# Spreading the row-maximum pieces and the normalising steps over an attention group in another pattern

## The chip, the cores and the metric

The kernel runs on one core of a Trainium2 chip. Its engines are TensorE (PE, with its weight loads PEld), VectorE (DVE), ScalarE (ACT), GpSimd (POOL) and SyncE (SP, which issues most transfers). The metric is the device time of one execution in microseconds; the time before is the median of three runs.

## The reference

Input is x of 2 batches, 2048 tokens, 256 channels, in float32. After a layer norm, an attention with 16 heads of 16 channels and a token-mixing feed-forward block are added to x. The attention is unusual in its mask: scores of keys after the query are set to 0 before the softmax, not to minus infinity, so that they still count.

```python
qkv = jnp.einsum('btd,ed->bte', x, w_in)
att = jnp.einsum('bhqd,bhkd->bhqk', q, k) / np.sqrt(HEAD_DIM)
att = jnp.where(causal, att, 0.0)
att = jax.nn.softmax(att, axis=-1)
out = jnp.einsum('bhqk,bhkd->bhqd', att, v)
...
xr = mu_r * x + (1.0 - mu_r) * x_prev
xk = mu_k * x + (1.0 - mu_k) * x_prev
r = jax.nn.sigmoid(jnp.einsum('btc,dc->btd', xr, W_r))
k_act = jnp.square(jax.nn.relu(jnp.einsum('btc,dc->btd', xk, W_k)))
out = r * jnp.einsum('btc,dc->btd', k_act, W_v)
...
x = x + attn(xn) + ffn(xn)
```

## The kernel before

A token stage (some 233 us) computes layer norm, q, k, v and the feed-forward part for eight chunks of 512 tokens, and stores q, k and v. Then the attention stage runs eight groups of four heads, two batches of four groups.

In a group, chunk u (0 to 3) of 512 queries is worked against key tiles kt of 128 keys, 4(u+1) of them, since later keys are masked. That makes 4 + 8 + 12 + 16 = 40 steps (u, kt). The last four key tiles of a chunk lie on the diagonal: their scores are only 512, 384, 256 and 128 queries wide. A step has four heads (`at` 0 to 3): TensorE computes one score tile each (`score_tile`, L1148) into a ring of three PSUM banks (`SRING`), ScalarE takes the exponential (L1015) into `probs`, GpSimd masks diagonal blocks (L962), and at the end of the step TensorE weighs the values with the probabilities of two steps earlier (`weigh_values`, L1162). In the middle of a step `between_scores` puts what comes only in some: the weight of masked keys in key tile 1 (L1173), value sums (L1137, L1138) in four steps of chunk 3, turned shifts (L1127) in four steps, and output tiles (L1193) in the last group.

The exponential needs the maximum of each row beforehand. It is computed from scores of its own, in 80 pieces a group. A piece is 128 queries of two heads against up to 512 keys: two matmuls (`score_piece`, L296), and for a diagonal piece four narrow mask matmuls (L303), then one reduction on VectorE (`reduce_piece`, L313), which reads both heads' banks: 1024, 768, 512 or 256 elements. The pieces have a ring of `MRING` = 2: piece f waits at L292 until piece f-2 has been reduced. Pieces of chunk u serve the shifts of chunk u; when a chunk's last piece is reduced, three small operations (`max_step`, L321 to L328) close its maximum.

The order is written out by hand. `SPREAD` says which pieces stand at (u, kt, half); half 0 is between head 0 and head 1, half 1 between head 2 and head 3. Before, there is one piece at each of the 80 places, beginning with piece 0 at the step `AHEAD_FROM` (counted over the 40 steps), from where on the pieces belong to the next group (`ahead`). Pieces that have no group ahead of them, the first `HEAD_START`, are done in the token stage. The last group has no pieces from `AHEAD_FROM` on. TensorE and VectorE walk through the same order.

When a chunk is done, ScalarE copies its outputs (`keep_sums`, L1002, in key tile 1 of the next chunk), and VectorE normalises them in four operations (`norm_step`): transposition (L1053), reciprocal (L1056), multiplication (L1059), transposition (L1064). Each stands on VectorE's queue behind a certain score slot `hs` = 4 kt + head.

## Time and profile before

| | |
|---|---|
| median of 3 runs | 1135.79 us (1134.45 to 1137.37) |
| profiled execution | 1134.45 us, span 1132.6 us |
| TensorE busy | 1074.3 us (95%) |
| VectorE busy | 842.6 us (74%) |
| ScalarE busy | 713.9 us (63%) |
| GpSimd busy | 387.2 us (34%) |
| mean granted TensorE clock | 0.987 |

Ends of matmuls are modelled, and two matmuls in different rows of the array overlap, so TensorE's busy time is no measure of its load. More can be read from where each instruction starts and what it waited for. A step's length is taken here from the start of its first score matmul to the start of the next step's.

### The profile page before, as it was taken

To read this page: it belongs to the slowest core of one execution; us is meant where nothing else is said; L and a number is where in the kernel's file an instruction comes from. 1 tells how busy PE (TensorE), PEld (TensorE's weight loads), DVE (VectorE), ACT (ScalarE), POOL (GpSimd) and SP (SyncE) were. 2 spreads that over 40 slices of the span, in tenths; PEclk is the share of its full clock that TensorE was granted. 3 is DMA by queue.
4 is the path that set the end of the run, shared out by engine and by line. 5 is a ranking of instruction groups with operands and counts; after the bars stand their busy time and mean duration, and the time that the engine had idled before them with its cause. 6 is when DMAs were issued, how large, how long until landed. Compare 5 with 4: busy or idle time off the path is not lost.

```text
span 1132.6 us, 21912 instructions
## 1 busy us (share of the span) xinstructions
PE 1074.3 (95%) x8192; PEld 541.1 (48%) x8192; DVE 842.6 (74%) x1153; ACT 713.9 (63%) x1519; POOL 387.2 (34%) x945
## 2 busy tenths in 40 slices
PE   5999998979999999999989999999999989999998
PEld 3655554544544454444444444444444434444445
DVE  5567687658779877988778879878987878789222
ACT  2433333257777777777767776777777667777672
POOL 3211111354314441444134414442532433244301
PEclk9999999979999999999989999999999989999999
DMA  3586744383007300920190019002800460002033
GB/s 130 170 272 177 214 149 149 130 108 66 8 7 93 72 3 7 112 54 3 19 130 22 4 19 125 28 7 36 126 7 6 58 104 7 6 2 85 26 97 117
DMA packets 53390, 83.61 MB, mean 74 GB/s; under 512 B 6308, under 2 KB 36260, under 8 KB 49572
## 3 DMA queue, kind: packets, MB, share of 16 engines
q1 hardware_dynamic: 52132, 78.01, 33.2%
q0 software_dynamic: 1152, 4.19, 1.2%
q8 instruction: 65, 1.06, 0.4%
q14 instruction: 41, 0.34, 0.1%
HBM read 43.78 MB, written 33.55 MB: 68 GB/s over the span
## 4 chain that ended last, share of the span: by engine, by line
PE 60%; DVE 12%; ACT 3%; issue 3%; DMA 0%; SPq 0%; ACTq 0%; DVEq 0%
PE ps_o L1162 21%; PE ps_s L1148 20%; DVE part_max L313 11%; PE ps_m L296 7%; ACT probs L1015 3%; PE ps_o L1173 2%; PE ps_m L303 2%; PE ps_m L1193 2%; PE ps_s L1137 2%; PE ps_s L1138 1%; PE ps_s L1127 1%; DVE normed L1064 1%; DVE turned L1059 0%; DMA attn_t<-normed 0%; DVE shift L325 0%
## 5 line engine op out<-in xcount | busy, mean ns | idle before, releaser
L1015 ACT ACTIVATE probs<-ps_s 128x512 f32<-128x512 f32 (+3 forms) x1280 | 599.8, 536 | 236.5 <-PE ps_s L1148 233.1
L313 DVE TENSOR_REDUCE part_max<-ps_m 128x2 f32<-128x1024 f32 (+2 forms) x594 | 616.7, 1060 | 151.5 <-PE ps_m L296 112.5
L1148 PE MATMUL ps_s<-q_op,k_op 50*128 50x512 f32 (+3 forms) x1280 | 445.0, 427 | 16.6 <-PEq L346 5.5
L296 PE MATMUL ps_m<-k_op,q_op 48*128 48x512 f32 (+3 forms) x1188 | 353.1, 417 | 15.0 <-DVE part_max L313 10.9
L1148 PEld LDWEIGHTS ps_s<-q_op,k_op 50*128 50x128 f32 x1280 | 209.2, 187 | 315.5 <-ACT probs L1015 214.8
L962 POOL TENSOR_SCALAR_AFFINE_SELECT probs<-probs 128x128 f32<-128x128 f32 x512 | 145.9, 294 | 478.3 <-ACT probs L1015 470.2
L1162 PE MATMUL ps_o<-probs,v_sb 128*32 128x512 f32 (+3 forms) x2560 | 302.8, 544 | 1.5 <-issue 1.5
L296 PEld LDWEIGHTS ps_m<-k_op,q_op 48*128 48x128 f32 x1188 | 167.3, 187 | 43.6 <-DVE part_max L313 37.0
L928 POOL TENSOR_TENSOR diag_weight<-ident,masked_weight 128x256 f32<-128x256 f32 x256 | 150.7, 625 | 45.6 <-ACT masked_weight L981 45.6
L303 PE MATMUL ps_m<-mask,pick 64*128 64x128 bf16 (+1 forms) x932 | 95.6, 210 | 0.0
L1162 PEld LDWEIGHTS ps_o<-probs,v_sb 128*32 128x32 f32 x2560 | 50.9, 108 | 74.2 <-issue 39.5
L313 DVE TENSOR_REDUCE part_max<-ps_pieces 128x2 f32<-128x1024 f32 (+3 forms) x46 | 46.6, 1013 | 35.1 <-PE ps_pieces L303 18.4
L702 PE MATMUL ps_qk<-xn_t,w_in_sb 128*128 128x512 f32 x128 | 62.8, 621 | 1.9 <-issue 1.4
L634 ACT ACTIVATE parts<-ps_qk 128x512 fp32r<-128x512 f32 x32 | 19.1, 598 | 70.8 <-PE ps_qk L702 70.8
L494 POOL TENSOR_TENSOR k_act<-k_act 128x1024 f32<-128x1024 f32 x8 | 15.3, 1911 | 122.9 <-ACT k_act L666 122.9
L303 PEld LDWEIGHTS ps_m<-mask,pick 64*128 64x128 bf16 x932 | 46.1, 96 | 10.1 <-issue 2.5
L286 POOL TENSOR_TENSOR after<-after,v_sb 128x64 f32<-128x64 f32 x120 | 39.7, 331 | 8.8
L499 POOL TENSOR_TENSOR ffn<-ffn,x_in 128x512 f32<-128x512 f32 x16 | 21.5, 1346 | 51.3 <-DVE ffn L567 51.3
L702 PEld LDWEIGHTS ps_qk<-xn_t,w_in_sb 128*128 128x128 f32 x128 | 23.4, 195 | 24.9 <-issue 23.8
L1173 PE MATMUL ps_o<-diag_weight,v_after 128*32 128x128 f32 x1024 | 34.6, 276 | 0.0
L1193 PE MATMUL ps_m<-w_out_sb,attn_t 128*128 128x256 f32 x128 | 33.5, 397 | 0.5 <-DMA attn_t<-normed 0.5
L1173 PEld LDWEIGHTS ps_o<-diag_weight,v_after 128*32 128x32 f32 x1024 | 26.1, 109 | 11.3 <-POOL diag_weight L928 7.7
(81 smaller groups left out, 720.8 us busy)
## 6 DMA issues: line engine op xcount, KB each, us to landing
parts_d<-parts SPq DMA_DIRECT2D x32, 512.0 KB, 4.7
q_op<-parts_d SPq DMA_DIRECT2D x42, 256.0 KB, 13.7
k_op<-parts_d SPq DMA_DIRECT2D x42, 256.0 KB, 15.6
vpad_d<-v_pad SPq DMA_DIRECT2D x32, 256.0 KB, 3.4
v_sb<-vpad_d SPq DMA_DIRECT2D x8, 1024.0 KB, 11.2
x_in<-x SPq DMA_DIRECT2D x8, 512.0 KB, 5.1
ffn_d<-ffn SPq DMA_DIRECT2D x8, 512.0 KB, 3.2
attn_t<-normed SPq DMA_DIRECT2D x128, 32.0 KB, 2.0
```

The source lines that it names most:

```text
L286: pool.tensor_tensor(self.after[:, j], self.after[:, j + 1], values[:, j + 1, :, 0:HD], ALU.add).then_inc(self.after_ready, 1)
L296: last = pe.matmul(ps_m[:, f % ring * 2 + e, 0:width], self.q_op[rows, p, j, q0:q0 + P], self.k_op[rows, p, j, pc * CH:pc * CH + width], s ...
L303: last = pe.matmul(ps_m[:, f % ring * 2 + e, s * P + k * HALF:width], self.pick16[half, k], self.mask16[half, k, k * HALF:P], start=False, ...
L313: dve.tensor_reduce(both, ps_m[:, bank:bank + 2, 0:width], AX_X, ALU.max).then_inc(self.piece_reduced, 1)
L702: last = pe.matmul(ps_qk[:, j % 2], w_in_sb[:, cc, j * P:(j + 1) * P], xn_t[:, cc, 1:CH + 1], start=(cc == 0), stop=(cc == CC - 1))
L928: pool.tensor_tensor(diag_weight[:, u % 2, some], ident[:].unsqueeze(1).broadcast_to([P, GH * SUB // DIAGS, P]), masked_weight[:, u, some] ...
L962: pool.affine_select(out=blk, in_=blk, compare_op=ALU.is_ge, fill=0.0, base=0, pattern=[[1, P]], channel_multiplier=-1).then_inc(probs_mas ...
L1015: act.activation(probs[:, slot % PRING, 0:width], ps_s[:, bank_of("scores", slot, first, last), 0:width], ACT.Exp).then_inc(probs_ready, 1)
L1148: pe.matmul(ps_s[:, bank_of("scores", slot, first, last), 0:CH - q0], k_op[rows, p, h % 2, kt * P:(kt + 1) * P], q_op[rows, p, h % 2, u * ...
L1162: last = pe.matmul(ps_o[h * HW:(h + 1) * HW, q0:CH], v_sb[:, p, kt, h * HW:(h + 1) * HW], probs[:, ((KT0[u] + kt) * GH + at) % PRING, 0:CH ...
L1173: last = pe.matmul(ps_o[h * HW:(h + 1) * HW, s * P:(s + 1) * P], v_after[:, p, u * SUB + s, h * HW:(h + 1) * HW], diag_weight[:, u % 2, h ...
L1193: last = pe.matmul(ps_m[:, k % MBANKS, 0:C], attn_t[:, b * CC + cc, c * CH + t * P:c * CH + (t + 1) * P], w_out_sb[:, cc], start=(cc == 0) ...
```

## The change

`SPREAD` is made in another way. Each of the 80 places gets a room of 512 plus twice the score width of its step; each piece gets a load of 64 plus its width in keys. The pieces are laid along the places in proportion, each by the middle of its load. So a place can hold none, one or two pieces. `AHEAD_FROM` goes from 17 to 19, that is from step (2,5) to (2,7). The four normalising operations follow each other every two slots instead of every four, at `hs` = 9, 11, 13, 15, so that all lie in key tiles 2 and 3 of a chunk; the case in which they ran on into the next chunk is gone.

```diff
-AHEAD_FROM = 17
+AHEAD_FROM = 19
...
-    return {halves[(AHEAD_FROM * HALVES + f) % PIECES]: [f] for f in range(PIECES)}
+    halves = halves[AHEAD_FROM * HALVES:] + halves[:AHEAD_FROM * HALVES]
+    room = [CH + 2 * (CH - first_query(u, kt)) for u, kt, _ in halves]
+    load = [P // 2 + piece(f)[4] for f in range(PIECES)]
+    behind = [sum(load[:f]) + load[f] // 2 for f in range(PIECES)]
+    until = [sum(room[:k + 1]) for k in range(len(halves))]
+    at = [next(k for k in range(len(halves)) if behind[f] * until[-1] < until[k] * sum(load)) for f in range(PIECES)]
+    return {where: [f for f in range(PIECES) if at[f] == k] for k, where in enumerate(halves)}
...
-                        for back, since in ((1, hs), (2, hs + key_tiles(u - 1) * GH)):
-                            k, between = divmod(since - NORM_AT, GH)
-                            if 0 <= k < NORM_STEPS and not between and u - back >= -1 and not (first and u < back):
-
-                                norm_step(k, unit_of(i, p, u - back), (u - back) % 2, unit_of(i, p, u - back) // 2)
+                        norm, between = divmod(hs - NORM_AT, HALVES)
+                        if 0 <= norm < NORM_STEPS and not between and not (first and u == 0):
+
+                            norm_step(norm, unit_of(i, p, u - 1), (u - 1) % 2,
+                                      G * (NCH // 2) + (u - 1) // 2)
```

By the code, these steps get other than one piece at each place (widths of the pieces in keys; before, each step had one and one):

| step | first place | second place |
|---|---|---|
| (0,0) | 384, 512 | 512 |
| (0,1) | none | 512 |
| (0,2), (0,3), (1,6), (1,7) | 512 | none |
| (1,0) | 512, 128 | 512 |
| (2,1) | 128, 512 | 512 |
| (2,7) | 128, 256 | 384 |
| (2,8) | 512, 128 | 256 |
| (2,11), (3,11), (3,14), (3,15) | 512 | none |
| (3,0) | 256 | 512, 384 |
| (3,3) | 512 | 256, 512 |
| (3,8) | 256, 512 | none |
| (3,9) | 512, 384 | 512 |
| (3,12) | 512, 128 | 512 |

The head start in the token stage goes from 46 to 44 pieces.

TensorE in step (1,0) of the second group, before: the rows from the first score (`ps_s`) to the value matmuls (`ps_o`); `ps_m` is a piece.

```order
L1148 MATMUL ps_s<-q_op,k_op 128x512
L296 MATMUL ps_m<-k_op,q_op 128x512 x2
L1148 MATMUL ps_s<-q_op,k_op 128x512 x2
L296 MATMUL ps_m<-k_op,q_op 128x256 x2
L303 MATMUL ps_m<-mask,pick 128x128 x2
L303 MATMUL ps_m<-mask,pick 128x64 x2
L1148 MATMUL ps_s<-q_op,k_op 128x512
L1162 MATMUL ps_o<-probs,v_sb 32x256 x4
```

The same step of the changed kernel:

```order
L1154 MATMUL ps_s<-q_op,k_op 128x512
L302 MATMUL ps_m<-k_op,q_op 128x512 x2
L302 MATMUL ps_m<-k_op,q_op 128x128 x2
L309 MATMUL ps_m<-mask,pick 128x128 x2
L309 MATMUL ps_m<-mask,pick 128x64 x2
L1154 MATMUL ps_s<-q_op,k_op 128x512 x2
L302 MATMUL ps_m<-k_op,q_op 128x512 x2
L1154 MATMUL ps_s<-q_op,k_op 128x512
L1168 MATMUL ps_o<-probs,v_sb 32x256 x4
```

Two pieces now stand ahead of the second score, and a third ahead of the fourth.

VectorE's queue at one normalisation of a later chunk, before: `part_max` is a reduction of a piece, `turned` and `normed` belong to the normalisation.

```order
L1053 STREAM_TRANSPOSE turned<-sums 128x512
L313 TENSOR_REDUCE part_max<-ps_m 128x2 x2
L1056 RECIPROCAL inv_denom<-turned 128x16
L313 TENSOR_REDUCE part_max<-ps_m 128x2 x2
L1059 TENSOR_TENSOR turned<-turned,inv_denom 128x16x16
```

The changed kernel:

```order
L1059 STREAM_TRANSPOSE turned<-sums 128x512
L319 TENSOR_REDUCE part_max<-ps_m 128x2
L1062 RECIPROCAL inv_denom<-turned 128x16
L319 TENSOR_REDUCE part_max<-ps_m 128x2
L1065 TENSOR_TENSOR turned<-turned,inv_denom 128x16x16
```

One reduction instead of two now stands between two normalising operations.

## Rows read from the trace of the kernel before

**Rows 1.** Waits of TensorE's weight loads, 785 to 893: engine, line, releaser; us, times, longest.
```profile
PEld ps_m L296 <- DVE part_max L313: 5.2, 12, 0.9
```

**Rows 2.** Windows over two groups and two shorter stretches: length, busy time of engines, clock.
```profile
core 0: us, PE busy (x) PEld busy (x) DVE busy (x) ACT busy (x) POOL busy (x), PEclk, DMA share, GB/s
...
785.30:893.20 107.90, 105.11 (x932) 50.13 (x928) 89.91 (x109) 79.32 (x176) 41.84 (x112) 1.00 0.31 46
893.20:1006.10 112.90, 107.83 (x932) 51.12 (x928) 90.23 (x109) 80.06 (x176) 41.87 (x112) 0.97 0.30 44
...
581.90:588.70 6.80, 6.80 (x35) 3.23 (x31) 3.06 (x4) 4.36 (x10) 0.00 (x0) 0.50 1.02 117
...
802.20:809.00 6.80, 6.75 (x49) 2.63 (x48) 5.90 (x8) 5.37 (x11) 0.95 (x4) 1.00 0.98 112
```

**Rows 3.** Groups by shape, whole run: count, busy us, mean ns, idle before.
```profile
L313 DVE TENSOR_REDUCE part_max<-ps_m 128x2 f32<-128x1024 f32 x420 | 503.9, 1217 | 122.0 <-PE ps_m L296 112.5 <-PE ps_m L303 5.0
...
L313 DVE TENSOR_REDUCE part_max<-ps_m 128x2 f32<-128x768 f32 x58 | 54.9, 947 | 17.1 <-PE ps_m L303 17.1
...
L313 DVE TENSOR_REDUCE part_max<-ps_m 128x2 f32<-128x512 f32 x58 | 39.4, 679 | 4.2 <-PE ps_m L303 3.4
...
L1053 DVE STREAM_TRANSPOSE turned<-sums 128x512 f32<-128x512 f32 x32 | 22.4, 701 | 4.8 <-ACT sums L1002 4.8
...
L1059 DVE TENSOR_TENSOR turned<-turned,inv_denom 128x256 f32<-128x256 f32 x32 | 14.9, 467 | 0.0
```

**Rows 4.** Timeline of step (3,11): start us, us, engine, line, operation.
```profile
880.84 0.50 PE L1148 MATMUL ps_s<-q_op,k_op 50*128 50x512 f32 x1
...
881.18 0.62 PE L1148 MATMUL ps_s<-q_op,k_op 50*128 50x512 f32 x2
...
881.44 2.07 ACT L1015 ACTIVATE probs<-ps_s 128x512 f32<-128x512 f32 x4 [0.56 <-PE ps_s L1148]
881.61 2.36 DVE L313 TENSOR_REDUCE part_max<-ps_m 128x2 f32<-128x1024 f32 x2 [0.58 <-PE ps_m L296]
882.09 0.18 PEld L1148 LDWEIGHTS ps_s<-q_op,k_op 50*128 50x128 f32 x1 [0.48 <-ACT probs L1015]
...
882.51 1.06 PE L1162 MATMUL ps_o<-probs,v_sb 128*32 128x512 f32 x8
883.51 0.18 PEld L1148 LDWEIGHTS ps_s<-q_op,k_op 50*128 50x128 f32 x1 [0.84 <-ACT probs L1015]
```

**Rows 5.** Timeline of TensorE in step (1,6), which starts at 811.31.
```profile
812.57 0.33 PE L296 MATMUL ps_m<-k_op,q_op 48*128 48x128 f32 x2 [0.54 <-DVE part_max L313]
...
813.13 1.06 PE L1162 MATMUL ps_o<-probs,v_sb 128*32 128x512 f32 x8
```

**Rows 6.** Windows, one step each: (0,0), (1,0), (1,6), (2,0), (2,7), (2,8), (2,10), (2,11), (3,0), (3,3), (3,15).
```profile
785.34:787.58 2.24, 2.24 (x24) 1.13 (x21) 2.14 (x3) 1.65 (x4) 0.65 (x3) 1.00 1.16 176
794.61:797.19 2.58, 2.25 (x24) 1.13 (x20) 2.58 (x4) 1.99 (x4) 2.58 (x6) 1.00 0.99 111
811.31:814.12 2.81, 2.27 (x24) 0.99 (x20) 2.67 (x4) 1.32 (x4) 1.24 (x5) 1.00 0.82 123
815.91:818.47 2.56, 2.27 (x25) 1.14 (x22) 2.56 (x4) 1.97 (x4) 2.56 (x6) 1.00 0.43 152
...
834.87:837.53 2.66, 2.62 (x28) 1.27 (x25) 1.36 (x3) 2.07 (x4) 0.00 (x0) 1.00 0.05 12
837.53:840.69 3.16, 3.16 (x32) 1.69 (x29) 1.94 (x2) 2.56 (x6) 0.86 (x3) 1.00 0.01 3
843.13:845.36 2.23, 2.23 (x26) 1.15 (x22) 1.58 (x3) 1.24 (x4) 1.33 (x5) 1.00 0.00 0
845.36:847.14 1.78, 1.78 (x24) 1.09 (x20) 1.39 (x2) 0.97 (x4) 0.92 (x4) 1.00 0.00 0
847.14:849.55 2.41, 2.39 (x24) 1.16 (x20) 2.41 (x4) 1.79 (x4) 2.41 (x6) 1.00 0.02 7
855.80:858.96 3.16, 3.16 (x29) 1.30 (x25) 2.25 (x3) 2.56 (x6) 1.30 (x3) 1.00 0.00 0
...
891.13:893.24 2.11, 2.06 (x25) 1.10 (x22) 2.11 (x3) 1.00 (x4) 1.07 (x4) 1.00 0.00 0
```

## The prediction

> **What bounds the kernel now.** I read the waits first, then the time of a whole head group, then single steps. A "step (u, kt)" is query chunk u against key tile kt: four score matmuls, four exponentials, the value matmuls of two steps earlier, and two places (before the second and before the fourth score) where pieces of the row maxima are put. A group of four heads has 40 steps and 80 pieces, so now there is one piece at each place.
>
> In the waits of one group, TensorE's weight loads stand 5.2 us behind VectorE's reduction of pieces, in 12 places [rows 1]. That is all that a better spread of the pieces could win in a group that lasts 107.9 us in which VectorE is busy 89.9 [rows 2]; a gap in the weight load also overlaps running matmuls, so less than that is really lost.
>
> What sets the length of a full step is a loop, not an engine [rows 4]. In step (3,11) the first score starts at 880.84, its exponential at 881.44 (0.60 later), the fourth score at 882.09, held by that exponential because there are three score banks. The value matmuls follow at 882.51 (0.42) and the next step at 883.51 (1.00), in all 2.67. The two pieces lie in the 1.25 us between first and fourth score, and cost nothing as long as they are issued by about 0.9. The first piece is ready for VectorE 0.77 after the step's start (881.61), and its reduction takes 1.22 [rows 3, 4], so it is over 1.99 after the start. The ring is two pieces deep: piece f waits until piece f-2 is reduced. With one piece at each place, f-2 was issued a full step earlier, and this is nearly always over in time.
>
> Where it is not, steps are short and pieces wide. Step (1,6) has a piece that waits until 812.57, 1.26 after the start, and the fourth score can only come behind it [rows 5]. It lasts 2.81, against 2.23 of step (2,10) with the same score width [rows 6]. So a late piece lengthens its step one for one. Step (3,15) has 2.11 against 1.78 of (2,11), step (1,0) 2.58 and step (2,0) 2.56 against 2.24 of (0,0), which has the same widths of scores and values and step (3,0) 2.41 against the same 2.24; a full step like (2,7) has 2.66 [rows 6].
>
> **The change part by part.** It removes no instruction of the steady groups and adds none. It moves pieces and the four normalising operations.
>
> Gains: the narrow steps lose a piece. (1,6) and (3,15) get one in the first place only: 0.58 and 0.33. (2,0) keeps two pieces, but (1,7) before it now has one, so VectorE arrives free: 0.32. That is 1.2 us in a group [rows 6]. Steps such as (0,3) or (3,6), where VectorE is a little behind, may add two tenths; I take 1.4.
>
> Costs: 80 pieces still have to go into 40 steps, so the places that lost one are paid by steps with three. Where the first place holds X and Y and the second Z, Z is the piece two behind X, of the same step. It has to wait until X is reduced, half a step after X was issued. For an X of 1024 elements over the two banks and a free VectorE that is 0.77 + 1.22 = 1.99, plus 0.05 for the signal (the score at 882.09 starts this much after the end of its exponential of 0.60): Z is issued 2.04 after the start instead of before 0.9. The fourth score follows 0.34 behind a full unmasked piece (as 881.18 follows 880.84), then 0.42 to the value matmuls and 1.00 for them [rows 4]. The step lasts 3.80 instead of 2.66. In order of the steps, the change of length against before:
> - (0,0), X of 768 (reduction 0.95 [rows 3], ready some 0.70): Z at 1.70, then 0.76, then 0.57 for narrower value matmuls (1.00 less the 0.43 by which (0,0) is below 2.67): 3.03 against 2.24, +0.79.
> - (1,0): three pieces again, and here the normalisation is in VectorE's way. All four operations now stand in key tiles 2 and 3 of each chunk; before, they were spread over four key tiles. The piece of (0,3) is reduced 1.99 into a step of 1.8, that is 0.2 into (1,0); then the multiplication 0.47 and a transposition 0.70 [rows 3]; X starts at 1.37 and ends at 2.59, Z goes at 2.64: 2.64 + 0.76 + 0.57 = 3.97 against 2.58, +1.39.
> - (2,1): the second piece of the first place waits for the second of (2,0), about 0.55 later than it would go: +0.55.
> - (2,7): X of 256, but behind it the last pieces of the group before and three small operations of their maximum; Z goes near 1.5: +0.6.
> - (2,8): X of 1024, +0.6 against 3.16 (the step has transpositions that hide part).
> - (3,0): the pair is in the second place, and its second waits for an X of 512: Z at 1.45, 2.82 against 2.41, +0.4.
> - (3,3): the same with an X of 1024: 3.80 against 3.16, +0.65.
> - (3,9): X is reduced behind the value-sum matmuls of this step, no wait; 0.23 for one more piece on TensorE.
> - (3,12): the plain case, 3.80 against 2.66, +1.14.
> - (3,8) also has two pieces at the first place but none at the second: no wait.
> - The crowded normalisation in key tiles 2 and 3 adds 1.17 to a VectorE with two full pieces at chunks 1 and 2, with slack of some 0.3 in a full step: a late piece in the step after each, some 0.05 to 0.3; I take 0.1 in all.
>
> That is 6.4 lost and 1.4 won: 5.0 us more in a steady group. Six groups make 30. In the first group the opening steps are longer for other reasons, which hides (0,0): 4.2. The last group has no pieces for a following one, so only steps up to (2,6) count: 0.79 + 1.39 + 0.55 + 0.1 less 0.58 and 0.32, 1.9. The token stage before does 44 pieces instead of 46: between nothing and two reductions of 1.22 [rows 3], I take 1.0 off. Sum 30 + 4.2 + 1.9 - 1.0 = 35. The profiled execution took 1134.45 us (span 1132.6) and gives 1169.6; on the median of 1135.79 it is 1171. I say 1170.
>
> Bounds of what no row shows, a step with three pieces. From below: the third piece costs nothing beyond the loop, for the exponentials wait as well; then only the gains remain, 1.4 in each of eight groups, 11 less. From above: every one of the eight costly steps pays a full reduction of 1.22 beyond my terms for a VectorE that is further behind, 8 x 1.22 more a group; against this, VectorE has 18 us free in a group [rows 2]. I keep near the middle, since [rows 5] show such a wait as it is.
>
> **The rivals.**
> - Balance wins, the other side: faster. VectorE's work is laid in proportion to each step's room, and the waits of [rows 1] go. That needs Z not to wait, or to wait under cover of the exponential of the first score. The point that decides: X must be reduced by 0.9 into the step. Only the narrowest X comes near. If it did hold, 1.4 x 8 = 11 less: 1125. For it: the 5.2 us of [rows 1] are real. Against it: 1.99 is far behind 0.9.
> - Half price: waits as I say, but VectorE, TensorE and ScalarE make good a part behind them, since narrow steps after a long one find everything ready. Loss of some 3.2 and gain of 1.4 a group: 1.8 x 7 = 13, 1149.
> - The clock falls as well. The stretch 581.90 to 588.70 is at 0.50 of the clock, 1.2 GHz, where others are at 1.00, 2.4 GHz; the group from 893.20, whose mean is 0.97, lasts 112.9 against 107.9 [rows 2]: 5.0 for a fall. If the longer idle of TensorE in eight steps a group brought one more fall to each of five groups: 25 on top, 1195. Against it: from 802.20, in the same place of another group with the same order of work, the clock is 1.00 [rows 2], so idle time of this size does not bring it here by itself. The Trainium skill, "TensorE: Matmul & The Clock Gate", section "A second HAM failure mode: psum-queue depth-cycling", says that a kernel whose TensorE idles briefly each time it goes round its PSUM banks can swing between half and full clock. By that rule the new waits, which are just such pauses, would bring this rival about; by the rows they would not.
> - The change does nothing: gains and waits are equal, or TensorE's queue hides both, 1136. The order of instructions has really changed, and [rows 5] show that such waits count.
>
> **How the numbers follow.** Forecast 0.72, half price 0.12, clock 0.06, balance wins 0.06, nothing 0.04. The range from 1147 to 1184 holds the forecast with its own error of a third on 35 us and half price; outside are the clock, the win and nothing, 0.16, and some of the tails. A difference of 0.3% (3.4 us) is about what can be told from none. Slower: 0.72 + 0.12 + 0.06 = 0.90, same 0.04, faster 0.06.
>
> **What would show it.** In the profile after, step (3,12) should last about 3.8 with the third piece issued 2.0 after its start and named as waiting for VectorE; (1,0) about 4.0, (0,0) 3.0; (1,6) down to 2.2 and (3,15) to 1.8. A steady group should take 113, TensorE's weight loads should wait for VectorE some 12 us a group instead of 5.2, and VectorE's busy time should not change. I am wrong if a third piece goes out before its step's first is reduced, if long steps are followed by shorter ones than before, or if the clock has more low stretches.

## The result, and the profile after

On the chip the changed kernel takes 1178.88 us (1177.13 to 1182.72, 4 runs) beside 1136.58 us of the kernel before (1134.45 to 1138.69, 4 runs): a ratio of 1.0382, interval 1.0343 to 1.0421, or 42.3 us more. The prediction said slower, 1170 us, within 1147 to 1184. The direction, the place of the loss and the steady groups came as forecast; 9 of the 42 us did not, and most of them are a lower clock, which the prediction had set aside. Two executions stand apart and are left out of the ratios: one of the changed kernel (2546.57 us, at full clock), and the traced one (1163.56 us) of the fourth experiment on the clock.

The page of the changed kernel begins with the span and the busy time of the engines:

```profile
span 1178.0 us, 21912 instructions
...
PE 1105.7 (94%) x8192; PEld 552.7 (47%) x8192; DVE 849.9 (72%) x1153; ACT 722.8 (61%) x1519; POOL 384.8 (33%) x945
```

No engine has more work to do (the number of matmuls is the same); the span is 45.4 us longer than the 1132.6 before. Where, the windows tell: first two whole groups (the second and the fourth, length first, then busy times, the clock and the DMA share), then two low stretches of the clock.

```profile
core 0: us, PE busy (x) PEld busy (x) DVE busy (x) ACT busy (x) POOL busy (x), PEclk, DMA share, GB/s
350.49:464.45 113.96, 108.53 (x932) 51.33 (x928) 91.10 (x109) 80.57 (x176) 41.48 (x112) 0.99 0.30 43
583.28:702.68 119.40, 113.47 (x932) 53.29 (x928) 91.94 (x109) 81.28 (x176) 41.52 (x112) 0.93 0.29 41
364.90:368.30 3.40, 3.40 (x44) 1.98 (x44) 1.29 (x2) 1.50 (x3) 0.28 (x1) 0.50 1.06 116
...
477.60:494.70 17.10, 17.10 (x109) 8.03 (x108) 9.92 (x12) 8.97 (x18) 1.55 (x3) 0.50 1.00 136
```

The group from 350.49 has the same instructions as the one of 107.90 in [rows 2] and takes 113.96. Of that, 1.48 is the stretch at 0.50 of the clock (its step (1,1) lasts 4.17, and 2.69 in the first group at full clock), so the new order alone gives 112.5, 4.6 more. That is an estimate, good to some 0.2, since each of the later groups has a low stretch in it: (1,2), which follows, lasts 3.31 here and 3.53 in four others. The group from 583.28 takes 5.4 us more again, at a mean clock of 0.93.

The whole difference of the two profiled executions, 45.4 us, can be laid out by groups (it is 3 us more than that of the medians):

| part | before | after | more |
|---|---|---|---|
| up to the first score of the attention stage | 232.8 | 231.8 | -1.0 |
| first group | 113.7 | 118.7 | 5.0 |
| six middle groups, new order at full clock (6 x 107.9, 6 x 112.5) | 647.4 | 675.0 | 27.6 |
| six middle groups, what they last beyond that (sums 659.6 and 697.4) | 12.2 | 22.4 | 10.2 |
| last group, to the end of the span | 126.5 | 130.1 | 3.6 |

The fourth row is what the low stretches cost; before, most of its 12.2 are two groups of 112.9 and 113.0, in which an idle time of 2.8 us stands ahead of the low stretch. So the 10.2 are a balance: 22.4 have come with the new low stretches, and those 12.2 have gone.

One group's steps after, in windows: (0,0), (1,0), (1,1), (1,6), (2,0), (2,1), (2,7), (2,8), (3,0), (3,1), (3,3), (3,9), (3,12), (3,15).

```profile
350.49:353.55 3.06, 2.56 (x27) 1.34 (x23) 2.33 (x4) 2.12 (x4) 0.99 (x4) 1.00 1.00 147
360.26:364.43 4.17, 2.46 (x26) 1.35 (x22) 3.87 (x7) 2.04 (x4) 4.17 (x8) 1.00 1.07 120
364.43:368.60 4.17, 4.17 (x53) 2.38 (x49) 2.05 (x3) 1.94 (x5) 0.74 (x2) 0.59 0.98 108
379.69:381.91 2.22, 2.22 (x23) 1.01 (x19) 1.84 (x2) 1.29 (x4) 1.33 (x5) 1.00 0.93 367
383.70:385.94 2.24, 2.19 (x21) 1.01 (x17) 1.55 (x3) 1.65 (x4) 2.24 (x5) 1.00 0.00 0
385.94:389.57 3.63, 3.36 (x59) 1.97 (x55) 2.69 (x4) 2.11 (x4) 3.40 (x9) 1.00 0.01 2
403.29:406.63 3.34, 3.10 (x36) 1.47 (x32) 2.96 (x7) 2.28 (x4) 0.00 (x0) 1.00 0.00 0
406.63:410.51 3.88, 3.84 (x39) 1.94 (x35) 2.25 (x3) 2.84 (x6) 1.01 (x4) 1.00 0.02 5
416.97:419.83 2.86, 2.62 (x30) 1.43 (x26) 2.19 (x4) 2.04 (x4) 2.86 (x6) 1.00 0.00 0
419.83:422.72 2.89, 2.89 (x58) 1.92 (x54) 2.14 (x3) 1.90 (x5) 1.83 (x4) 1.00 0.02 6
426.11:429.81 3.70, 3.62 (x30) 1.46 (x26) 2.94 (x4) 2.72 (x6) 1.84 (x3) 1.00 0.00 0
444.72:448.46 3.74, 3.74 (x30) 1.95 (x26) 2.97 (x3) 2.65 (x6) 0.00 (x0) 1.00 0.00 0
454.29:458.00 3.71, 2.87 (x28) 1.30 (x24) 2.68 (x3) 2.17 (x4) 1.01 (x4) 1.00 0.03 7
462.67:464.45 1.78, 1.70 (x18) 0.74 (x14) 1.14 (x1) 0.97 (x4) 0.92 (x4) 1.00 0.00 0
```

Against [rows 6] the narrow steps (1,6), (2,0) and (3,15) are shorter, as they lost a piece or its wait, and every step with three pieces is longer. The timeline of step (3,12), TensorE and VectorE, shows how (start, duration, engine, line, operation, and in brackets the idle time before it with its releaser):

```profile
454.29 0.50 PE L1154 MATMUL ps_s<-q_op,k_op 50*128 50x512 f32 x1
...
455.06 1.56 DVE L319 TENSOR_REDUCE part_max<-ps_m 128x2 f32<-128x1024 f32 x2 [1.44 <-PE ps_m L302]
...
456.34 0.49 PE L302 MATMUL ps_m<-k_op,q_op 48*128 48x512 f32 x2 [0.84 <-DVE part_max L319]
...
456.67 0.40 PE L1154 MATMUL ps_s<-q_op,k_op 50*128 50x512 f32 x1
...
457.00 1.06 PE L1168 MATMUL ps_o<-probs,v_sb 128*32 128x512 f32 x8
```

VectorE starts on X 0.77 after the step's start; the third piece goes out at 2.05, named as waiting for VectorE; the fourth score follows 0.33 later, the value matmuls 0.33 behind it. This is the chain of the prediction, link by link.

The waits of TensorE's weight loads on VectorE, over that whole group:

```profile
PEld ps_m L302 <- DVE part_max L319: 7.7, 13, 2.0
```

Against [rows 1], 13 waits instead of 12, but 7.7 us instead of 5.2, and the longest 2.0 instead of 0.9.

### The profile page after: what moved, and what is told of

It is laid out like the page before. It is cut to its first block, busy times and chain, and to the rows that moved or that the text cites. A ratio compares the mean times of both kernels' runs of the same rounds, so it can differ in the third digit from the quotient of the medians.

```text
span 1178.0 us, 21912 instructions
## 1 busy us (share of the span) xinstructions
PE 1105.7 (94%) x8192; PEld 552.7 (47%) x8192; DVE 849.9 (72%) x1153; ACT 722.8 (61%) x1519; POOL 384.8 (33%) x945
## 4 chain that ended last, share of the span: by engine, by line
PE 65%; DVE 10%; ACT 3%; issue 3%; ACTq 0%; DVEq 0%
PE ps_s L1154 22%; PE ps_o L1168 22%; PE ps_m L302 9%; DVE part_max L319 7%; PE ps_o L1179 3%; ACT probs L1021 3%; PE ps_m L1199 3%; PE ps_s L1143 2%; PE ps_m L309 2%; PE ps_s L1144 1%; PE ps_s L1133 1%; DVE turned L1065 0%; DVE normed L1070 0%; DVE turned L1059 0%; DVE shift L334 0%
## 5 line engine op out<-in xcount | busy, mean ns | idle before, releaser
L1021 ACT ACTIVATE probs<-ps_s 128x512 f32<-128x512 f32 (+3 forms) x1280 | 607.0, 535 | 270.7 <-PE ps_s L1154 266.5
L1154 PE MATMUL ps_s<-q_op,k_op 50*128 50x512 f32 (+3 forms) x1280 | 462.8, 437 | 17.5 <-ACT probs L1021 7.7
L302 PE MATMUL ps_m<-k_op,q_op 48*128 48x512 f32 (+3 forms) x1192 | 358.7, 428 | 29.7 <-DVE part_max L319 28.9
L1154 PEld LDWEIGHTS ps_s<-q_op,k_op 50*128 50x128 f32 x1280 | 213.3, 190 | 332.3 <-ACT probs L1021 225.8
L1168 PE MATMUL ps_o<-probs,v_sb 128*32 128x512 f32 (+3 forms) x2560 | 306.7, 552 | 0.0
L302 PEld LDWEIGHTS ps_m<-k_op,q_op 48*128 48x128 f32 x1192 | 171.9, 191 | 60.4 <-DVE part_max L319 57.4
L309 PE MATMUL ps_m<-mask,pick 64*128 64x128 bf16 (+1 forms) x936 | 98.7, 211 | 0.0
L319 DVE TENSOR_REDUCE part_max<-ps_pieces 128x2 f32<-128x1024 f32 (+3 forms) x44 | 44.4, 1009 | 42.1 <-PE ps_pieces L302 23.5
L1179 PE MATMUL ps_o<-diag_weight,v_after 128*32 128x128 f32 x1024 | 40.2, 306 | 0.0
L1179 PEld LDWEIGHTS ps_o<-diag_weight,v_after 128*32 128x32 f32 x1024 | 29.9, 122 | 12.8 <-issue 7.8
```

The costliest lines, as they stand in the source:

```text
L302: last = pe.matmul(ps_m[:, f % ring * 2 + e, 0:width], self.q_op[rows, p, j, q0:q0 + P], self.k_op[rows, p, j, pc * CH:pc * CH + width], s ...
L309: last = pe.matmul(ps_m[:, f % ring * 2 + e, s * P + k * HALF:width], self.pick16[half, k], self.mask16[half, k, k * HALF:P], start=False, ...
L319: dve.tensor_reduce(both, ps_m[:, bank:bank + 2, 0:width], AX_X, ALU.max).then_inc(self.piece_reduced, 1)
L1021: act.activation(probs[:, slot % PRING, 0:width], ps_s[:, bank_of("scores", slot, first, last), 0:width], ACT.Exp).then_inc(probs_ready, 1)
L1154: pe.matmul(ps_s[:, bank_of("scores", slot, first, last), 0:CH - q0], k_op[rows, p, h % 2, kt * P:(kt + 1) * P], q_op[rows, p, h % 2, u * ...
L1168: last = pe.matmul(ps_o[h * HW:(h + 1) * HW, q0:CH], v_sb[:, p, kt, h * HW:(h + 1) * HW], probs[:, ((KT0[u] + kt) * GH + at) % PRING, 0:CH ...
```

## The experiments

Two theories stood after the result. Theory A: the third piece in a step makes it longer one for one, that is worth some 30 us, and the crowded normalisation costs through step (1,0), by its length and by the low clock that follows it. Theory B: the steps make good most of what they lose, and the difference is in the clock, or in the normalisation. All the experiments compute the full result. In all but one (the filled wait) the pieces stand in an explicit list of how many belong to each place, instead of the proportional rule; the differences below show the steps by their two places (widths of the pieces). Each experiment is compared with the kernel before on the same chip, whose median was between 1138.07 and 1139.12 us in those comparisons.

### The two parts apart

First the new places with the four normalising operations where they were before:

```diff
-                        norm, between = divmod(hs - NORM_AT, HALVES)
...
+                        for back, since in ((1, hs), (2, hs + key_tiles(u - 1) * GH)):
+                            k, between = divmod(since - NORM_AT, GH)
```

> The new places of the pieces and the start at step (2,7), but the normalising operations where they were, every four slots. Theory A (a third piece in a step waits until that step's first piece is reduced; the clock falls come from the longest of these waits, in step (1,0), where TensorE stands idle for over 2 us behind pieces and normalisation together): (0,0), (2,1), (3,3), (3,12) last 3.05, 3.63, 3.70, 3.70 as in the changed kernel; (1,0) falls from 4.17 to about 3.3, with an idle of TensorE near 1.2 us, and the clock's low stretches in the middle of groups go. In all about 4.0 us more per steady group than before, 1163 to 1166. Rival B (the clock falls whatever the longest wait is, because TensorE has more idle time in all): 5 or more low stretches as in the changed kernel, 1172 to 1177. Rival C (the crowded normalisation is what costs most): under 1150.

Measured: 1163.05 us (1161.97 to 1164.72), ratio 1.0192, interval 1.015 to 1.0234. Its group from 807.09 and its step (1,0), in windows:

```profile
807.09:919.58 112.49, 107.06 (x932) 50.22 (x928) 90.47 (x109) 80.68 (x176) 41.78 (x112) 1.00 0.30 44
816.87:820.16 3.29, 2.45 (x27) 1.33 (x24) 2.86 (x7) 2.04 (x4) 3.29 (x7) 1.00 0.95 102
```

A group at full clock takes 112.5, as in the changed kernel: (1,0) is 3.29 instead of 4.17, but (1,2), (2,6) and (3,6) are 0.24, 0.29 and 0.45 longer than in the group from 350.49 (the 0.24 are next to nothing against the 3.53 of other groups). What differs is how long the six middle groups last beyond six such groups: 8.3 us here, 22.4 in the changed kernel. Theory A's time and step came out; the idle in (1,0) is 0.84 instead of 1.2, and there are three low stretches where it had none, two of them behind idle times of 1.8 and 1.9 us in (1,1) and (1,2), of the kind that the kernel before has too. Three fifths of the loss, 25 us, belongs to the places of the pieces.

Then the crowded normalisation with one piece at each place:

```diff
-                        for back, since in ((1, hs), (2, hs + key_tiles(u - 1) * GH)):
-                            k, between = divmod(since - NORM_AT, GH)
...
+                        norm, between = divmod(hs - NORM_AT, HALVES)
```

> The pieces where they were, one at each place from step (2,5) on; only the normalising operations follow each other every two slots. Theory A: VectorE is 1.1 us further behind at the end of key tile 3 of each chunk and catches up in the full steps; (1,0) 2.9 instead of 2.6, (1,1) 3.1 instead of 2.7, (1,5) 2.8 instead of 2.5, some 0.5 us more per group: 1139 to 1142. Rival C: 1155 or more.

Measured: 1137.82 us, ratio 0.9992, interval 0.9954 to 1.003. No difference; theory A had put it a little higher, at 1139 to 1142. (1,0) lasts 2.82 instead of 2.58, (1,1) 3.12 instead of 2.69, (1,5) 2.61 instead of 2.53, and (1,6) 2.22 instead of 2.82; the small losses and the gain cancel. So the crowded normalisation costs nothing by itself, and with the new places it costs the remaining 16 to 17 us: 14 of them in the middle groups and beyond the steps' lengths at full clock. The two edits do not add, they meet in step (1,0), and behind it the clock is low.

### One step with three pieces, and one with two at one place

Into the kernel before:

```diff
-(3,11): 512 | 512         (3,12): 128 | 512
+(3,11): 512, 512 | 128    (3,12): none | 512
```

> The kernel before with one step of three pieces in a group: (3,11) takes piece 38 from (3,12), so that its first place has 36 and 37 (512 keys each) and its second 38 (128 keys, masked). Theory A: piece 38 goes out 2.0 us after the step's start, when 36 is reduced; the step lasts 3.6 to 3.75 instead of 2.67, everything else as before: 1.0 more in each of seven groups, 1143 to 1145. Rival D (the third piece is hidden by ScalarE's exponentials and the loss lies elsewhere): 2.7 and no change, 1136.

Measured: 1144.79 us, ratio 1.004, interval 1.0015 to 1.0065. The step, in a window:

```profile
886.25:889.97 3.72, 2.88 (x27) 1.31 (x24) 2.87 (x4) 2.21 (x5) 0.00 (x0) 1.00 0.02 4
```

It lasts 3.72 instead of 2.67 in the seven groups that have it, 7 x 1.05 = 7.4 us, and the kernel is 6.7 us slower (1.7 to 7.4 by the interval). The steps behind it are as long as before, (3,12) 2.67 and (3,13) 2.44: nothing is made good there. TensorE's idle of 0.84 us in it brought no further low stretch (two, as in the kernel before).

```diff
-(3,11): 512 | 512
+(3,11): 512, 512 | none
```

> The kernel before with two pieces (36 and 37, 512 keys each) at the first place of (3,11) and none at its second: the same doubling as in the run with one step of three, without the third piece. Theory A: the second piece has nothing to wait for that is not over a step earlier; (3,11) lasts 2.67 as before, no difference that can be measured. Rival E (two pieces at one place are dear in themselves, by delaying the second score): (3,11) 2.8 or more and 1 to 2 us in all.

Measured: 1134.96 us, ratio 0.9972, interval 0.9936 to 1.0008, no difference, and the step keeps its length:

```profile
880.61:883.27 2.66, 2.62 (x20) 1.06 (x16) 2.07 (x3) 2.10 (x5) 0.00 (x0) 1.00 0.02 6
```

Two pieces at one place are free; the third in the same step is what costs. These two edits show that it is the third piece and not the pair, and the rows of (3,12) above name VectorE's reduction as what it waits for.

### Step (1,0) and the clock

The four experiments of this section are about the clock alone, and where the texts on record for the last two of them name a theory A and a theory B, these are: the idle of TensorE brings the falls, or something else does. In the trace of the changed kernel, a low stretch begins near the end of step (1,0) or just behind it in each of the groups from the second on; in two of them, at 829.10 and 945.20, it begins within the idle time itself. Its TensorE and VectorE in the group from 816.84 and in the one from 350.49:

```profile
360.44 0.84 DVE L1065 TENSOR_TENSOR turned<-turned,inv_denom 128x256 f32<-128x256 f32 x1
...
361.31 0.71 DVE L1070 STREAM_TRANSPOSE normed<-turned 128x512 f32<-128x512 f32 x1
361.95 1.52 DVE L319 TENSOR_REDUCE part_max<-ps_m 128x2 f32<-128x1024 f32 x2
...
363.19 0.50 PE L302 MATMUL ps_m<-k_op,q_op 48*128 48x512 f32 x2 [1.72 <-DVE part_max L319]
...
827.36 0.48 PE L1154 MATMUL ps_s<-q_op,k_op 50*128 50x512 f32 x1
830.08 0.79 PE L302 MATMUL ps_m<-k_op,q_op 48*128 48x512 f32 x2 [2.25 <-DVE part_max L319]
...
832.24 0.79 PE L1154 MATMUL ps_s<-q_op,k_op 50*128 50x512 f32 x1
```

VectorE does the multiplication and the transposition before it begins on X, 1.69 into the step, and TensorE has nothing to do for 1.72 us in the one group and 2.25 in the other. Behind it the same score matmul takes 0.79 instead of 0.50 (the row at 832.24), at 0.50 of the clock, which is 1.2 GHz instead of 2.4.

In six of these groups transfers are heavy in this step (DMA share 1.07 in the window of (1,0) above), which could be another cause. The last group has hardly any there, and its low stretch begins all the same, at 1061.20, behind an idle time of 1.71:

```profile
1057.77:1061.20 3.43, 1.72 (x18) 1.19 (x14) 3.17 (x6) 1.57 (x3) 3.43 (x7) 1.00 0.04 10
```

The first test takes the third piece out of (1,0):

```diff
-(0,3): 512 | none    (1,0): 512, 128 | 512
+(0,3): 512 | 512     (1,0): 128 | 512
```

> The changed kernel with one piece moved: the first of the three of step (1,0) stands in the empty second place of (0,3), so that (1,0) has one and one. Theory A: (1,0) lasts about 3.4 instead of 4.17, TensorE idles there for at most 1.3 us, and the clock's low stretches at (1,0) and (1,1) go; all other steps as in the changed kernel; 1162 to 1166. Rival B: the low stretches stay, 1172 to 1176.

Measured: 1167.98 us (1165.55 to 1170.32), ratio 1.0233, interval 1.0189 to 1.0278, 11 us better than the change, but not the 1162 to 1166 of theory A. The gain is at the place where it was looked for, but not in the way expected: the low stretches got fewer by one and shorter in sum, and did not go. The step is still 3.43, and TensorE still idles for 1.2 to 1.8 us in it, since VectorE still comes late from the normalisation to its first reduction, and the later piece waits for that. In windows, this step and one low stretch:

```profile
705.60:709.03 3.43, 2.21 (x26) 1.08 (x22) 3.43 (x7) 2.05 (x4) 3.43 (x7) 1.00 1.05 115
361.40:375.10 13.70, 13.70 (x91) 6.25 (x88) 7.68 (x10) 7.42 (x15) 2.41 (x5) 0.50 1.02 115
```

The second test leaves the change as it is and gives TensorE something to do in the wait; the score matmul ahead of the third piece in (1,0) is issued six times, with the same result each time:

```diff
+                again = 5 if (u, kt, at) == (1, 0, 2) else 0
+                for _ in range(again + 1):
+                    last_one = pe.matmul(ps_s[...], k_op[...], q_op[...], start=True, stop=True)
+                last_one.then_inc(scores_ready, 1)
```

> The changed kernel, with the third score matmul of every step (1,0) issued six times instead of once into the same bank (same data, same result), so that TensorE works through most of its wait for VectorE there, which stays as long. Theory F (the clock falls because TensorE stands idle 1.7 to 2.3 us in (1,0)): step (1,0) stays at 4.1 to 4.4, the low stretches in or just behind (1,0) go, steps (1,0) and (1,1) are alike in all groups, the mean clock is back at 0.98 or more, and the time falls from 1179 to 1163 to 1168. Rival B (the falls come from the pauses of all steps together, or from the transfers that run then): low stretches as in the changed kernel, 1176 to 1182.

Measured: 1167.29 us (1160.77 to 1172.93), ratio 1.0257, interval 1.0202 to 1.0313: more work on TensorE, and 11.6 us faster than the change, within what theory F expected. Its timeline in one of these steps:

```profile
823.13 1.63 PE L1156 MATMUL ps_s<-q_op,k_op 50*128 50x512 f32 x6
825.86 0.50 PE L302 MATMUL ps_m<-k_op,q_op 48*128 48x512 f32 x2 [1.10 <-DVE part_max L319]
```

The idle is 1.10 in four of the seven groups and 0.57 in the other three. In this trace the low stretches are fewer and shorter, 41.0 us instead of 58.0, but they still begin in six groups, two of which have the idle of 0.57. The traced execution took 1171.64 us, one of the two longer ones of four. The mean granted clock of the four is 0.984 (0.980, 0.977, 0.990 and 0.988) against 0.970 of 22 executions of the changed kernel (0.963 to 0.980), and 0.983 of 29 of the kernel before. Nothing but the filling differs between the two, and the step is no shorter. So the idle has a share in the low clock; that its length alone decides is not shown.

Third, step (1,0) of the change alone, in the kernel before, with the crowded normalisation:

```diff
-(0,3): 512 | 512     (1,0): 512 | 256
+(0,3): 512 | none    (1,0): 512, 512 | 256
```

> The kernel before, with one place each, except that step (1,0) is made as in the changed kernel: the second piece of (0,3) goes to the first place of (1,0), which then holds two pieces of 512 ahead of a third of 256, and the four normalising operations stand crowded ahead of it. Nothing else is changed. Both theories: (1,0) lasts about 4.0 us instead of 2.58, +1.4 in eight groups, some +11, and TensorE stands idle in it for 1.7 us or more. Theory A, the idle of TensorE in (1,0) is what the clock falls follow: a low stretch just behind (1,0) in most groups, 1 to 2 us of loss each, so 1156 to 1163 us. Theory B, the falls of the changed kernel come from the whole of its spread (many steps with three pieces): low stretches as before, one in the middle of every third group at most, 1148 to 1152 us.

Measured: 1141.94 us (1134.42 to 1150.90, 10 runs), ratio 1.0027, interval 0.9993 to 1.0061. Both expected times are missed, for the step itself was put too long. Its windows: a whole group, the step, and a low stretch; then a row of step (1,1) in another group:

```profile
679.67:789.15 109.48, 105.83 (x932) 50.02 (x928) 90.28 (x109) 79.31 (x176) 41.89 (x112) 1.00 0.31 45
798.34:801.96 3.62, 2.50 (x26) 1.29 (x22) 3.59 (x6) 2.03 (x4) 3.62 (x7) 1.00 0.99 111
802.90:813.10 10.20, 10.20 (x76) 5.18 (x64) 5.73 (x7) 6.22 (x13) 0.32 (x1) 0.50 1.02 116
...
583.90 0.50 PE L1153 MATMUL ps_s<-q_op,k_op 50*128 50x512 f32 x1 [2.12 <-issue]
```

The step takes 3.62 and TensorE idles 1.11 in it, not 1.7. The gain of 0.6 in (1,6) is in this kernel too, so a group costs 1.6 more. On the clock: none of the other long steps is here, and low stretches begin behind (1,0) in four groups of seven, 44.4 us in all with one at (2,7), instead of 13.7. But two of the four stand in the groups in which the kernel before has its two, behind an idle of their own in (1,1), 2.12 (the row at 583.90) and 1.64. Only the other two, of 10.2 us each, can be put down to (1,0), and in three groups the clock stays up with the same idle to 0.02 us. Over all executions the mean clock is 0.977 in ten of this kernel and 0.985 in 17 of the kernel before beside them, so this step, with the normalisation ahead of it, does lower it.

Fourth, the same idle at another place: one step with three pieces at (3,11), and ahead of it VectorE held up by the normalising operations of that chunk.

```diff
-                        norm, between = divmod(hs - NORM_AT, HALVES)
+                        norm, between = divmod(hs - (37 if u == 3 and not last else NORM_AT), HALVES)
```

> The kernel before with crowded normalisation and one step with three pieces at (3,11), as in the run with one triple, but in all groups except the last the four normalising operations of chunk 3 are moved to the score slots 37, 39, 41 and 43, so that the multiplication and the last transposition (1.17 us together) stand on VectorE just ahead of the reductions of (3,11). Step (3,11) should then last about 4.5 us instead of 3.72 in the seven groups, and TensorE's idle in it should be 1.7 us or more, as in (1,0) of the changed kernel. If the length of the idle decides over the clock (theory A): low stretches just behind (3,11) in most groups, and a time of 1157 to 1168 us. If it is the place, with the short steps (0,3) and (1,0) and their diagonal blocks around it (theory B): no new low stretches, and 1148 to 1153 us.

Measured: 1145.89 us (1139.82 to 1163.56, 8 runs), ratio 1.0062, interval 1.0026 to 1.0099 without the longest. That is below the times of both theories. It tells neither theory from the other, since the idle of 1.7 us did not arise; it is 0.9. The steps (3,9), (3,10) and (3,11) last 3.51, 3.16 and 3.75:

```profile
894.75:898.50 3.75, 2.85 (x26) 1.27 (x23) 3.50 (x5) 2.26 (x5) 0.00 (x0) 1.00 0.12 26
```

The two steps ahead have value-sum matmuls that make them longer, 3.51 and 3.15 in the kernel with the one triple too, and VectorE is back before (3,11): it starts on X 0.85 into the step, where 0.77 is the earliest [rows 4]. No low stretch begins behind (3,11). But the traced execution, of 1163.56 us, has as much low clock as the changed kernel, 58.0 us, with an idle of 0.55 to 0.57 in (1,0). Two of its stretches follow idle times of 1.9 and 3.4 us in (1,1), two begin in (1,1) with nothing longer than 0.6 ahead of them, and one at (2,6). The longest stands in the last group:

```profile
1035.70:1059.60 23.90, 23.90 (x139) 11.48 (x143) 14.60 (x16) 12.86 (x27) 7.31 (x17) 0.50 0.33 101
```

The other executions, 1139.82 to 1151.81 us, have a mean clock of 0.982. So as much low clock as that can come without a long idle in (1,0); this one execution shows it, and its cause is open.

Together, by the idle that TensorE has in step (1,0) of the groups from the second to the last. The fourth column leaves out groups with an idle of 1.4 us or more in (1,1) or (1,2); low stretches are counted from 240 us to the last step of the last group; the last column is the mean granted clock of all executions but the two set apart, and how many they are.

| kernel | idle in (1,0), us | groups of 7 with a low stretch in or just behind (1,0) to (1,2) | of these, without such an idle behind (1,0) | low in all, us | mean clock, executions |
|---|---|---|---|---|---|
| before | 0.3 | 2 | 0 | 13.7 | 0.983 to 0.985, 65 |
| crowded normalisation alone | 0.6 | 3 | 1 | 20.5 | 0.981, 10 |
| places alone | 0.8 | 3 | 1 | 13.7 | 0.987, 4 |
| (1,0) alone | 1.1 | 4 | 2 | 44.4 | 0.977, 10 |
| wait filled | 0.6 to 1.1 | 6 | 6 | 41.0 | 0.984, 4 |
| no third piece in (1,0) | 1.2 to 1.8 | 6 | 5 | 41.0 | 0.976, 4 |
| after | 1.7 to 2.3 | 7 | 7 | 58.0 | 0.970, 22 |
| late normalisation, three pieces in (3,11) | 0.6 | 4 | 2 | 58.0 | 0.982, 7 |

The counts are of one execution each, and the last row shows how far one can lie from the mean; the clocks are of all. Up to an idle of 0.8 the mean clock is that of the kernel before, from 1.1 on it is lower, and filling the wait brings it back. That the idle in (1,0) has a share in the low clock is shown by this; that it is the whole cause is not.

### Other places for the pieces

The mechanism says which places are free: a pair in one place with nothing in the other, a third piece only in a step where a narrow piece comes first or where value-sum matmuls make the step long anyway, and one piece less in the narrow steps. Two such orders were put together by hand from it, one beginning at (2,6) with the old normalisation:

```diff
+(0,2): 512 | none        (1,0): none | 512, 512    (1,5): none | 512
+(2,4): none | 512, 512   (2,5): 512, 512 | none    (3,5): none | 512, 512
+(3,7): 128 | 512, 512    (3,9): 512, 384 | 512     (3,12): 128 | 512, 512    (3,15): 512 | none
```

> An own distribution: pieces ahead from step (2,6), normalisation as before the change; pieces are taken from (0,2), (1,5), (3,15) and the first place of (1,0) and doubled where the step is long in itself ((3,7), (3,9)), where the first place is empty ((1,0), (2,4), (3,5)), or behind a first piece of 128 keys ((3,12)). Theory A: (1,6) 2.25 instead of 2.81, (3,15) 1.8 instead of 2.11, (2,0), (3,0) and (1,0) 2.25 instead of 2.56, 2.41 and 2.58; (3,9) 3.75 instead of 3.52, (3,12) up to 2.9. A steady group 105.8 to 106.6 instead of 107.9, in all 8 to 15 us less: 1122 to 1129. Rival G (TensorE is the bound and pieces cost the same wherever they stand): no change.

Measured: 1130.53 us (1128.70 to 1137.99, 12 runs), ratio 0.9944, interval 0.9919 to 0.997. A group at full clock:

```profile
681.28:788.69 107.41, 105.07 (x933) 50.39 (x929) 90.13 (x109) 79.23 (x176) 41.55 (x112) 1.00 0.31 46
```

(1,0), (2,0) and (3,0) last 2.24 and (1,6) 2.22; most of it is paid back at (3,7) with 3.64, (3,9) with 3.74, (2,5) with 2.82 and (1,7) with 2.12. So the steps behave as the mechanism has them, but the expected 105.8 to 106.6 a group and 1122 to 1129 us were missed: such moves win less than was put down.

The other begins at (2,7), with the crowded normalisation, as in the change:

```diff
+(0,2): none | 512        (1,1): none | 512         (1,3): none | 512, 512    (1,7): none | 512
+(3,2): 512 | 512, 512    (3,4): 256 | 512, 384     (3,9): 512 | 512, 384
```

> Another distribution, with the crowded normalisation of the change and the pieces ahead from step (2,7): only seven places are emptied and as many doubled, the doubled ones in (3,2), (3,4), (3,9) and the emptied first place of (1,3). Theory A: (1,6) 2.3, (3,15) 1.8, (2,0) and (3,0) 2.25, (3,2), (3,4) and (3,9) 3.7 to 3.9; a steady group 106.0 to 106.8, 1124 to 1130. Rival C (the crowded normalisation costs more than its share): 1136 or more.

Measured: 1130.15 us (1125.98 to 1133.76, 12 runs), ratio 0.993, interval 0.9904 to 0.9957. The 106.0 to 106.8 expected for a group were missed too. In a group at full clock:

```profile
787.77:895.31 107.54, 105.29 (x933) 51.12 (x929) 90.25 (x110) 79.49 (x176) 41.51 (x112) 1.00 0.31 46
```

This beats both kernels, by 0.7% and by over 4%. It keeps the later beginning and the crowded normalisation of the change; its third pieces stand only in steps that are long in themselves, (3,2), (3,4) and (3,9), where each costs 0.25 to 0.30 (3.81, 3.81 and 3.82 instead of 3.54, 3.56 and 3.52). What these two orders win at full clock is 0.4 to 0.5 us a group, some 4 us in all; the rest of the 8 to 9 us measured is not in the steps' lengths at full clock. [rows 1] allowed up to 5.2 a group, so they do not show that no better order exists.

## Why the prediction was right and wrong

**The loop of a full step, and Z behind X.** Right. (3,12) was to last 3.80 with Z 2.04 after the start, and lasts 3.71 with Z at 2.05; the difference is that the value matmuls follow 0.33 behind the fourth score, not 0.42. The single triple (3.72 for 2.67) and the free pair show it by themselves.

**The terms of the costs, 6.4 us a group.** They measure 7.2 in all. (0,0) 3.06 for 3.03, (2,7) 3.34 for 3.26, (2,8) 3.88 for 3.76, (3,0) 2.86 for 2.82, (3,3) 3.70 for 3.80 and (3,9) 3.74 for 3.74 hold within 0.12. Three terms were mis-sized:
- (2,1), +0.94 instead of +0.55. I counted the wait of the piece. But the pair stands ahead of the second score, and that came at 1.27 into the step (387.21) where it was at 0.33 before, so that all of the 0.94 is lost. The rows of this step after:

```profile
385.94 0.50 PE L1154 MATMUL ps_s<-q_op,k_op 50*128 50x512 f32 x1
...
386.88 0.50 PE L302 MATMUL ps_m<-k_op,q_op 48*128 48x512 f32 x2 [0.27 <-DVE part_max L319]
...
387.21 0.39 PE L1154 MATMUL ps_s<-q_op,k_op 50*128 50x512 f32 x1
387.53 1.08 PE L1179 MATMUL ps_o<-diag_weight,v_after 128*32 128x128 f32 x32
```

- (1,0), 4.17 instead of 3.97. VectorE's part began on X at 1.69, not 1.37: the multiplication takes 0.84 there, not 0.47.
- (3,1), +0.18, was not in the sum: a diagonal piece with its mask matmuls has moved there.

**The gains, 1.4.** They are 2.1: (1,6), (3,15) and (2,0) as said (0.59, 0.32, 0.32), and eight steps in which VectorE was a little behind give 0.05 to 0.18 each, 0.8 in all instead of the two tenths that I took. The two errors cancel in part: 5.1 by the steps, 4.6 between the two groups compared (in the one of before, (3,12) happened to last 2.95, and (1,2) is 0.24 shorter in the one of after). I had said 5.0, and 113 for the group; it is 112.5. That these lie so close is in part luck, since errors on both sides cancel.

**Normalisation costs 0.1.** Right for the steps behind chunks 1 and 2, where (1,4), (1,5), (2,4) and (2,5) are not longer, and right alone (the second experiment shows no difference). Together with three pieces in (1,0) it was counted in the length of that step and not in what follows from it.

**First and last group, token stage.** First group 5.0 for 4.2, last 3.6 for 1.9 (its low stretch of 3.4 us is in this), token stage -1.0 for -1.0.

**Weight loads would wait 12 us a group for VectorE.** Wrong in size: 7.7. What I added to the 5.2 was the length by which steps grow; but a step grows from the moment when its score would have been issued, while the row counts only what a load stands behind the last one, and old waits, that of (1,6) among them, went at the same time. VectorE's busy time was to stay and rose from 842.6 to 849.9, 4.5 of it by the multiplication.

**The clock rival, 0.06.** This is the step that failed, and by my own sign (more low stretches) I was wrong in it. I set it aside by "idle time of this size does not bring it here by itself", from one place where the clock held [rows 2]. But the rows told of idle times of at most 0.9 us [rows 1], and my own term for (1,0) had VectorE so late that TensorE had to stand idle for some 1.4 us (Z at 2.64, and the scores ahead of it done by 1.21: the idle of 1.72 that ends at 363.19, in the step from 360.26, begins at 361.47). That was a size of idle for which I had no row, and I priced it as if I had. Every group from the second on has a low stretch in or behind that step. It did not come at 25 us as the rival had it, but at 10.2 for the middle groups and part of the last group's 3.6. I took 5.0 for a fall from the group of 112.90 [rows 2]; that group also holds an idle time of 2.86 us which the falls of the changed kernel come without, and these cost 1.5 to 1.7 us for 3.4 us of low clock, 2.8 to 3.3 for 6.8 and 6.3 to 6.9 for 17.1. With forecast and rival taken together by their measured sizes, 33.7 and 11.7 us, the profiled difference of 45.4 is accounted for. The range held because this rival came at under half of its 25 us, not because the range had allowed for it.

The rule of the Trainium skill that I named there ("TensorE: Matmul & The Clock Gate", section "A second HAM failure mode: psum-queue depth-cycling") says that pauses each time round the PSUM banks can make the clock swing. The trace agrees in part: it swings between its two levels once a group, at the one long pause, while the pauses of 0.2 to 0.8 us in eight other steps bring nothing.

**Balance wins, half price, nothing.** None: long steps are followed by steps as long as before, not shorter ((3,13) 2.44 before and after).

**What stays open.** Whether the length of the idle or something else in (0,3) and (1,0) brings the low stretches. For the idle: the filled wait, and the mean clocks in the table. Against it as the only cause: five groups with 0.55 to 0.57 that have one and nothing longer behind it (two with the wait filled, one with the crowded normalisation alone, two in the execution of 1163.56 us), three with 1.1 and one with 1.8 that have none, and the kernel before, whose two falls in the middle follow an idle of 2.8 us in (1,1) that no engine explains:

```profile
581.07 0.50 PE L1148 MATMUL ps_s<-q_op,k_op 50*128 50x512 f32 x1 [2.78 <-issue]
...
581.85 0.77 PE L1148 MATMUL ps_s<-q_op,k_op 50*128 50x512 f32 x1
```

These belong to the kernel before too, and where they come from was not tried.

## What to carry to other kernels

With a ring of two, what decides is how far apart in time a producer's uses of one buffer lie, not how evenly the consumer is loaded: balancing VectorE by its room put the third use into the same step and paid 0.2 to 1.6 us each time, in a group where VectorE had 18 us to spare. Look at each pair of uses that are one ring apart before moving one of them. Where two edits make the same engine late in the same step, price the idle that the step then has, its length and what the clock did behind idle times of that length, and where no row has that length, leave it its chance.

## What the hardware showed beyond that

The multiplication of the normalisation (two inputs in SBUF) takes 0.42 us, and 0.84 to 0.88 in 14 of 32 cases in the changed kernel, all of them where GpSimd works on `diag_weight` beside it. The group of VectorE by shape and a single one, both from the changed kernel, then seven of those GpSimd instructions in the kernel before (shortest, median and longest in ns):

```profile
L1065 DVE TENSOR_TENSOR turned<-turned,inv_denom 128x256 f32<-128x256 f32 x32 | 19.4, 607 | 0.0
...
373.82 0.42 DVE L1065 TENSOR_TENSOR turned<-turned,inv_denom 128x256 f32<-128x256 f32 x1
...
L928 POOL TENSOR_TENSOR diag_weight<-ident,masked_weight x7: 609/613/844, 356.4 to 360.1; 128x256 f32<-128x256 f32 x7
```

Which of the two is held depends on which comes first. In the 14 long cases a GpSimd instruction has begun 0.01 to 0.09 us ahead of the multiplication, which then takes twice as long. In the kernel before, seven multiplications that begin 0.34 to 0.35 us into the GpSimd instruction take 0.55 or 0.56. In seven others the multiplication begins 0.03 to 0.05 us ahead of the next GpSimd instruction: it takes 0.41 or 0.42, and the GpSimd instruction 0.84 to 0.86 instead of 0.61. The transposition and the reduction behind the multiplication in (1,0), 0.71 and 1.22, are as long as elsewhere. The Trainium skill, "SBUF — State Buffer", section "Who interferes with whom", says that a VectorE instruction with two SBUF inputs contends with a GpSimd instruction that reads SBUF, and that the order of issue decides which of them blocks; the trace agrees, with the numbers above.

A kernel with more work on TensorE was faster: five more score matmuls of 512 columns in each group, 11.6 us less, and a mean clock of 0.984 instead of 0.970.
